# Graph kernel, edge sort and filter stage: 12 filter steps, in place of 8, per iteration of the third piece's ranking loop, and the groups' bucket table from one compare and one product with ones

## The chip, the cores and the metric

One core of one Trainium2 chip runs the whole program. The metric is the device time of one execution in microseconds (us); lower is better. Times are given as the median of the runs shown, and the trace is of one profiled execution. Engines are named as in the profile: PE (TensorE matmul), PEld (its weight loads), DVE (VectorE), ACT (ScalarE), POOL (GpSimd), SP (SyncE, which here only issues DMAs).

## The reference

Two layers, each a graph part and a feed-forward part, on 6250 nodes of 512 values and 100000 edges. Only the first graph part matters here. For every edge it needs a "filter", an expansion of 20 edge features:

```python
h = shifted_softplus(f_ij @ Wf1 + bf1)
W = (h @ Wf2 + bf2) * rcut_ij[:, None]
...
x_ij = jnp.concatenate([m_s, m_v, m_w, m_t], axis=1)
agg = jax.ops.segment_sum(x_ij, idx_i, num_segments=n)
```

In the call `idx_i` is `src`, which is in random order, so the kernel first sorts the edges by the node that they are summed into.

## The kernel before, in words

The program is a row of stages, each a block with one instruction stream per engine: `sort_and_filter` (from the start to about 1.3 ms), `edge_sums`, `node_layers`, `neighbour_sums`, `experts`. The change touches `sort_and_filter` alone.

**What that stage computes.** Each of the 128 partitions holds 784 edges (`COLS`). An edge's target node belongs to one of 49 buckets of 128 nodes (`NB`; a 50th takes the padding). The stage counts the edges of each bucket, gives each bucket whole groups of 256 rows in the tensor `rows` (440 groups, `NG`), computes for each edge its place in there (`pos`), and scatters to that place a row of 520 values: the edge's filter (512 values) and some words. `first[b]` is the number of the first group of bucket b.

**Ranking (DVE).** The places are worked out in three pieces of 112, 224 and 448 columns (`PIECES`). For a piece the DVE runs a loop of 5 iterations (`NBKT // 10`) with 5 pairs of buckets each. A pair is two compares (L626), two scans (L631), two products (L635), two copies of one column (L638) and two additions to `pos` (L641). When a piece is done, L650 writes its places and raises `placed`, for which ACT's `words` waits: 7, 14 and 28 iterations' worth. So the first two pieces serve 21 iterations, that is 84 steps, of the scatter loop below.

**Filter steps (all engines).** A step makes the filters of 4 columns of edges, and the stage has 196 of them, numbered n. PE's `quad` does for step n: wait for `h_ok` (h of step n), four filters (each a bf16 bias product L384 and a float32 product L385 into one of four PSUM banks), between the first and the second one the hidden layer of step n+2 (L379), and between the second and the third one the transposes of step n+3 (L373). ACT does softplus in three operations (L465, L468, L471) and `send` (L489), one for each filter, from PSUM to `stage`. DVE's `filter_step(n)` splits features in every second step (L544, L545), then makes h of step n+1 (`add_softplus`, L584), then copies the transposed features (L612), which waits for PE's transposes in step n (`turned >= n + 4`). h and the hidden layer have two buffers. POOL scatters: one indirect DMA (L361) for each column, so four for each step. `stage` has two halves of 8 columns; ACT's `words` (L480 to L482) waits until the 8 scatters that last read its half have landed.

**What sets the order around the change.** DVE is one stream, in program order, and its filter steps are woven by hand into its other work: none in piece 1, `per = 4` for each iteration of piece 2 (20 steps, 0 to 19), `per = 8` in piece 3 (40 steps, 20 to 59), then 24 (60 to 83) between the 48 operations of a table of the groups' buckets (L659), and 12 more (84 to 95) by themselves. From step 96 on (`EMB0 = 24` iterations of four) the steps are woven with the embedding of the nodes (`embed_pair`, PE L393 and L399), two steps for each of 49 tiles.

**The table.** `bkt_f[1 + g]` is the bucket of group g: the number of buckets b from 1 to 48 with `g >= first[b]`. Before, each b is one DVE operation over 440 elements (L659, `is_ge` with `first[b]`, then add). Behind it stand nine operations that turn it into the tables of the next stage (L667 to L675).

Of the kernel before, what the change touches and what calls it, by code (L numbers as in the profile page):

```python
# [14 lines left out]
ALU = mybir.AluOpType  # L15
# [8 lines left out]
P = 128  # L24
# [107 lines left out]
def sort_and_filter(nc, io, shared):  # L132

    with ExitStack() as ctx:
        m = Space(nc, ctx, "p1")
        const = m.sb("const", [P, C_END])
        bkt_f = m.sb("bkt_f", [P, NG + 1])
        ident = const[:, C_ID:C_ID + P]
        rec = m.sb("rec", [P, COLS, REC])
        ints = m.sb("ints", [P, 2 * COLS], I32)  # L140
# [226 lines left out]
        @block.tensor  # L367
        def _(pe):
            def turn(n, u):

                pe.wait_ge(split_ok, n // 2 + 1 if isinstance(n, int) else 2 * n[0] + n[1] // 2 + 1)
                for c in range(4):
                    mm = nc.tensor.transpose(ps_f[:, c * P:(c + 1) * P].bitcast(F32R),  # L373
                                             split[:, u // 2, 4 * (u % 2) + c].rearrange("p a b w -> p (a b w)"), ident_r[:])
                mm.then_inc(turned, 1)

            def hidden(n, k):
                pe.wait_ge(fT_ok, n + 1)
                nc.tensor.matmul(ps_h[:, k, :], wf1_r[:], fT[:], start=True, stop=True).then_inc(pre_h, 1)  # L379

            def filters(n, k, c):

                pe.wait_ge(sent_ok, ONE + 4 * n + c - 3)
                nc.tensor.matmul(ps_w[:, c, :], ones_h[0:65, :], bias[0:65, :], start=True, stop=False)  # L384
                nc.tensor.matmul(ps_w[:, c, :], h[:, k, c * P:(c + 1) * P], wf2[:],  # L385
                                 start=False, stop=True).then_inc(w_ok, 1)

            def turn_x(t, k):
                pe.wait_ge(xn_ok, t + 1)
                pe.wait_ge(row_ok, ONE + t)  # L390
                for j in range(4):
                    part = xn[:, k, 0:P] if j == 0 else xn[:, k, P + j - 1:D:3]
                    mm = nc.tensor.transpose(ps_x[:, j, :], part, ident)  # L393
                mm.then_inc(x_turned, 1)

            def embed_x(t):
                pe.wait_ge(xT_ok, ONE + t + 1)
                for j in range(4):
                    mm = nc.tensor.matmul(ps_x[:, j, :], xT[:, j, :], (w_s if j == 0 else w_v)[:], start=True, stop=True)  # L399
                mm.then_inc(embedded, 1)  # L400

            def quad(i, u, more_h=True, more_t=True):

                n = 4 * i + u
                pe.wait_ge(h_ok, n + 1)
                filters(n, u % 2, 0)
                if more_h:
                    hidden(n + 2, u % 2)
                filters(n, u % 2, 1)
                if more_t:  # L410
                    turn((i, u + 3), (u + 3) % 4)
                filters(n, u % 2, 2)
                filters(n, u % 2, 3)

            pe.wait_ge(ready, 3)
            pe.wait_ge(loaded, 48)
            pe.wait_ge(w_loaded, 16 * 8)
            pe.wait_ge(wf1_ok, 1)
            turn(0, 0)
            hidden(0, 0)  # L420
            turn(1, 1)
            hidden(1, 1)
            turn(2, 2)
            pe.wait_ge(counted, 1)
            nc.tensor.matmul(ps_w[:, 0, 0:64], const[:, C_TRI:C_TRI + P], count[:], start=True, stop=True)
            nc.tensor.matmul(ps_w[:, 1, 0:64], ones[:], count[:], start=True, stop=True).then_inc(summed, 1)
            pe.wait_ge(scaled, 1)
            pe.wait_ge(bias_ok, 1)
            pe.wait_ge(starts_ok, 1)
            with pe.Fori(0, EMB0) as i:  # L430
                for u in range(4):
                    quad(i, u)
            with pe.Fori(EMB0, NB - 1) as i:
                for u in range(4):
                    t = 2 * i - 2 * EMB0 + u // 2
                    if u % 2 == 0:
                        turn_x(t, u // 2)
                    else:
                        embed_x(t)
                    quad(i, u)  # L440
            turn_x(NB - 1, 0)
            for u in range(4):
                quad(NB - 1, u, u < 2, u < 1)
                if u == 0:
                    embed_x(NB - 1)
# [83 lines left out]
        def _(dve):  # L529
# [22 lines left out]
            with dve.Fori(0, NBKT // 5) as b5:  # L552
                link.enter(b5, 5)
                for k in range(5):
                    link.n += 1
                    if k >= 2:
# [20 lines left out]
            nc.vector.tensor_scalar(blank_f[:, NB:NB + 1], first[:, NB:NB + 1], 1.0, None, ALU.add)  # L577
            link(nc.vector.tensor_scalar(blank_f[:, NB + 1:], const[:, C_GRP + 2:C_GRP + 2 + N_SPARE], first[:, NB:NB + 1],
                                         float(NG_ROWS - 1), ALU.add, ALU.min))
            nc.vector.tensor_copy(blank_i[:], blank_f[:]).then_inc(starts_ok, 1)  # L580

            def add_softplus(n, k):
# [31 lines left out]
            done, steps = 0, 0  # L614
            for w, size in enumerate(PIECES):
                cols = slice(done, done + size)
                per = (0, 4, 8)[w]
                links = per // 2
                with dve.Fori(0, NBKT // 10) as b10:
                    if links:  # L620
                        link.enter(b10, links)
                    for pair in range(5):
                        base = (w * (NBKT // 2) + 5 * b10 + pair) * 10
                        at = [ds(10 * b10 + 2 * pair + k, 1) for k in range(2)]
                        for k in range(2):
                            nc.vector.tensor_scalar(match2[:, k, 0:size], bucket[:, cols],  # L626
                                                    const[:, ds(C_BKT + 10 * b10 + 2 * pair + k, 1)], None,
                                                    ALU.is_equal).then_inc(link_s, 1)
                        for k in range(2):
                            dve.wait_ge(link_s, base + 1 + k)  # L630
                            nc.vector.tensor_tensor_scan(place2[:, k, 0:size], match2[:, k, 0:size], zero[:, 0:size],  # L631
                                                         before[:, at[k]], ALU.add, ALU.add).then_inc(link_s, 1)
                        for k in range(2):
                            dve.wait_ge(link_s, base + 3 + k)
                            nc.vector.tensor_tensor(match2[:, k, 0:size], place2[:, k, 0:size], match2[:, k, 0:size],  # L635
                                                    ALU.mult).then_inc(link_s, 1)
                        for k in range(2):
                            nc.vector.tensor_copy(before[:, at[k]], place2[:, k, size - 1:size]).then_inc(link_s, 1)  # L638
                        for k in range(2):
                            dve.wait_ge(link_s, base + 8 + k)  # L640
                            nc.vector.tensor_tensor(pos[:, cols], pos[:, cols], match2[:, k, 0:size],  # L641
                                                    ALU.add).then_inc(link_s, 1)
                        dve.wait_ge(link_s, base + 10)
                        for step in range(pair * per // 5, (pair + 1) * per // 5):
                            filter_step(steps + per * b10 + step, step % 4, steps // 4 + per // 4 * b10 + step // 4)
                    if links:
                        link.leave(NBKT // 10)
                if w == 0:
                    unit_vectors()
                nc.vector.tensor_copy(rec[:, cols, R_PLACE].bitcast(U32), pos[:, cols]).then_inc(placed, size // 16)  # L650
                done += size
                steps += per * (NBKT // 10)

            nc.vector.tensor_copy(shared["const"][:], const[:, 0:C_KEPT])
            link(nc.vector.memset(bkt_f[:], 0.0))
            with dve.Fori(0, (NB - 1) // 8) as b8:
                link.enter(b8, 10)
                for k in range(8):
                    link(nc.vector.scalar_tensor_tensor(out=bkt_f[:, 1:], in0=const[:, C_GRP:C_GRP + NG],  # L659
                                                        scalar=first[:, ds(8 * b8 + k + 1, 1)], in1=bkt_f[:, 1:],  # L660
                                                        op0=ALU.is_ge, op1=ALU.add))
                    if k % 2 == 1:
                        filter_step(steps + 4 * b8 + k // 2, k // 2, steps // 4 + b8)
                link.leave((NB - 1) // 8)
            steps += 4 * ((NB - 1) // 8)
            bkt_i, keep, slot_i, out_i, last_i = (shared[k] for k in ("bkt_i", "keep", "slot_i", "out_i", "last_i"))
            link(nc.vector.tensor_copy(bkt_i[:], bkt_f[:]))  # L667
            link(nc.vector.memset(keep[:], 0.0))
# [1485 lines left out]
```

## Time and profile before

| | us |
|---|---|
| median of 3 runs (lowest, highest) | 6045.26 (6043.62, 6047.65) |
| profiled execution, its own time | 6043.78 |
| its span in the trace | 6042.0 |
| piece 3 of the ranking: first compare starts, L650 starts | 273.42, 517.49 |
| copy L612 of step 79, of step 95, of step 96 | 618.27, 703.56, 714.38 |
| busy over the whole span: PE, DVE, POOL, ACT | 4875.7, 3814.0, 3246.1, 2626.7 |

The start of one DVE operation, the copy L612, marks each filter step, since there is one for each step up to 192. Step 19 is the last in piece 2, step 59 the last in piece 3.

### The profile page before, as it was taken

The page shows a single profiled execution, that of the slowest core. Times are in us where ns is not written, and L with a number is a line of the kernel's source. Part 1 is how long each engine was busy: PE and PEld are TensorE (multiplying, and loading weights), DVE is VectorE, ACT ScalarE, POOL GpSimd, SP SyncE. Part 2 cuts the span into 40 slices and gives each one's busy share as a digit, 9 for nine tenths or more (in the row PEclk, how much of TensorE's full clock was granted, in tenths as well). Part 3 has the DMA queues.
Part 4 walks back from the last instruction along what each step waited for, and adds up shares of the span by engine and source line. Part 5 has one row for each costly group of instructions (what it writes and reads, how often), then busy time and mean ns, then how long its engine had stood idle before and what let it go on. Part 6 is the DMA issues. An engine that isn't in the chain of part 4 may idle for free. (4 is left out here: it accounts for less than half of the span.)

```text
span 6042.0 us, 102768 instructions
## 1 busy us (share of the span) xinstructions
PE 4875.7 (81%) x24229; PEld 3274.9 (54%) x24230; DVE 3814.0 (63%) x6903; ACT 2626.7 (43%) x6588; POOL 3246.1 (54%) x3698
## 2 busy tenths in 40 slices
PE   0889999979999999999996677777777777249970
PEld 0434455558888888888885444322222226226640
DVE  8987566658888888888885666455555544412224
ACT  1677877756666666666663333100000001012220
POOL 1677777767677777676672000277777770320016
PEclk7999999989999999999998789899999995569995
DMA  6555677767777777777777234267777772243337
GB/s 260 217 204 226 247 275 278 276 218 253 254 253 254 252 253 254 254 252 253 253 248 252 87 133 150 94 209 209 209 209 209 209 189 62 95 167 115 115 114 230
DMA packets 402789, 1252.40 MB, mean 207 GB/s; under 512 B 64748, under 2 KB 78272, under 8 KB 401856
## 3 DMA queue, kind: packets, MB, share of 16 engines
q0 software_dynamic: 219200, 721.66, 36.7%
q1 hardware_dynamic: 120192, 296.02, 13.5%
q10 hardware_dynamic: 63360, 234.32, 12.0%
q8 instruction: 12, 0.20, 0.0%
q14 instruction: 25, 0.20, 0.0%
HBM read 843.99 MB, written 407.76 MB: 207 GB/s over the span
## 5 line engine op out<-in xcount | busy, mean ns | idle before, releaser
L1472 POOL DMA_INDIRECT p_got<-table_b,p_index x880 | 836.5, 951 | 926.1 <-ACT p_index L1462 652.4
L824 POOL DMA_INDIRECT p_got<-table_a,p_words x880 | 911.7, 1036 | 588.3 <-DMA p_words<-rows 281.5
L1500 PE MATMUL p_ps_a<-p_got,p_hot 128*128 128x512 f32 x1760 | 833.1, 618 | 305.0 <-DMA p_got<-table_b,p_index 219.8
L361 POOL DMA_INDIRECT rows<-p_stage,p_index x784 | 808.4, 1031 | 410.7 <-issue 341.2
L852 PEld LDWEIGHTS p_ps_a<-p_hot,p_m 128*128 128x128 f32 x5280 | 728.9, 192 | 232.9 <-issue 0.6
L887 ACT ACTIVATE p_hot<-p_hot,p_words 128x128 f32<-128x128 f32 x2640 | 820.1, 389 | 14.4
L385 PE MATMUL p_ps_w<-p_wf,p_h 128*128 128x512 f32 x1568 | 819.1, 603 | 0.0
L937 DVE SCALAR_TENSOR_TENSOR p_sums<-p_sums,edge_keep,p_ps_a 128x1024 f32 x441 | 564.7, 1280 | 348.0 <-PE p_ps_a L855 346.6
L1500 PEld LDWEIGHTS p_ps_a<-p_got,p_hot 128*128 128x128 f32 x1760 | 325.4, 194 | 812.4 <-issue 740.1
L855 PE MATMUL p_ps_a<-p_hot,p_m 128*128 128x128 f32 x5280 | 734.5, 276 | 0.0
L852 PE MATMUL p_ps_a<-p_hot,p_m 128*128 128x128 f32 x5280 | 732.3, 275 | 0.0
L849 PE MATMUL p_ps_a<-p_hot,p_m 128*128 128x384 f32 x1760 | 714.5, 488 | 0.0
L855 PEld LDWEIGHTS p_ps_a<-p_hot,p_m 128*128 128x128 f32 x5280 | 661.6, 192 | 0.0
L489 ACT ACTIVATE p_stage<-p_ps_w,p_stage 128x512 f32<-128x512 f32 x784 | 535.1, 684 | 236.2 <-PE p_ps_w L385 217.7
L1523 DVE TENSOR_TENSOR all_acc<-all_acc,p_ps_a 128x512 f32 x441 | 303.3, 688 | 474.2 <-PE p_ps_a L1500 362.2
L882 ACT ACTIVATE p_apart<-all_const,p_words 128x128 f32<-128x128 f32 x880 | 305.5, 394 | 592.3 <-PE p_ps_a L855 471.7
L1466 ACT CAST p_index<-p_kept_i 128x4 uint32 x216 | 41.8, 193 | 1059.3 <-DMA p_got<-table_b,p_index 1059.3
L384 PE MATMUL p_ps_w<-p_bias,p_ones_h 65*128 65x512 bf16 x784 | 308.9, 394 | 139.4 <-DVE p_h L584 128.9
L926 DVE TENSOR_TENSOR p_m<-p_got,p_words 128x768 f32<-128x768 f32 x440 | 420.7, 956 | 0.0
L927 DVE TENSOR_TENSOR p_m<-p_got,p_words 128x768 f32<-128x768 f32 x440 | 418.2, 951 | 0.0
L385 PEld LDWEIGHTS p_ps_w<-p_wf,p_h 128*128 128x128 f32 x1568 | 311.2, 198 | 105.0 <-issue 81.3
L848 PE MATMUL p_ps_a<-p_hot,p_m 128*128 128x128 f32 x1760 | 341.3, 276 | 9.8 <-DVE p_m L927 9.8
(297 smaller groups left out, 7225.5 us busy)
## 6 DMA issues: line engine op xcount, KB each, us to landing
p_words<-rows ACTq DMA_DIRECT2D x440, 520.0 KB, 4.0
rows<-p_zeros SPq DMA_DIRECT2D x98, 520.0 KB, 2.7
packed<-p_zeros SPq DMA_DIRECT2D x53, 512.0 KB, 7.7
p5b_rows<-packed SPq DMA_DIRECT2D x106, 256.0 KB, 2.6
results<-p5b_y SPq DMA_DIRECT2D x106, 256.0 KB, 2.0
agg<-p_sums SPq DMA_DIRECT2D x49, 512.0 KB
p_agg<-agg SPq DMA_DIRECT2D x49, 512.0 KB, 4.8
p_got<-table_a,p_words POOLq DMA_INDIRECT x880
```

The lines of the kernel that those rows point to most:

```text
L361: nc.gpsimd.indirect_dma_start(out=io["rows"], out_offset=bass.IndirectOffsetOnAxis(ap=index[:, k, c:c + 1], axis=0), in_=stage[:, k, c, : ...
L385: nc.tensor.matmul(ps_w[:, c, :], h[:, k, c * P:(c + 1) * P], wf2[:], start=False, stop=True).then_inc(w_ok, 1)
L489: nc.scalar.mul(stage[:, k, at, 0:D], ps_w[:, c, :], stage[:, k, at, W_CUT:W_CUT + 1]).then_inc(sent_ok, 1)
L824: nc.gpsimd.indirect_dma_start(out=got[:, u, c, :], out_offset=None, in_=io["table_a"], in_offset=bass.IndirectOffsetOnAxis(ap=words[:, u, ...
L849: nc.tensor.matmul(A[:, P:512], m02[:, u, c, 1, :], hot[:, u, c, 1:4, :].rearrange("p k n -> p (k n)"), start=False, stop=last, skip_group ...
L852: nc.tensor.matmul(B[:, 0:P], m1[:, u, c, k, :], hot[:, u, c, 1 + k, :], start=first and k == 0, stop=False, skip_group_check=True)
L855: mm = nc.tensor.matmul(B[:, (k + 1) * P:(k + 2) * P], m3[:, u, c, k, :], one, start=False, stop=last and k == 2, skip_group_check=True)
L887: last = nc.scalar.mul(hot[:, u, c, 1 + k, :], hot[:, u, c, 0, :], words[:, u, c, W_Y + k:W_Y + k + 1])
L926: nc.vector.tensor_tensor(m1[:, u], v, W[0], ALU.mult)
L937: nc.vector.scalar_tensor_tensor(out=total, in0=total, scalar=keep[:, ds(entry, 1)], in1=ps_a[:, k].rearrange("p b n -> p (b n)"), op0=ALU ...
L1472: nc.gpsimd.indirect_dma_start(out=got[:, k, c, :], out_offset=None, in_=io["table_b"], in_offset=bass.IndirectOffsetOnAxis(ap=index[:, k, ...
L1500: nc.tensor.matmul(ps_a[:, g, :], hot[:, u % 2, c, :], got[:, u, c, :], start=(c % 2 == 0), stop=(c % 2 == 1)).then_inc(spent, 1)
```

## The change

`per` of the third piece goes from 8 to 12, so that the loop holds 60 filter steps (20 to 79) in place of 40. A step index counts on from there, and the loop of plain steps behind the table, `(4 * EMB0 - steps) // 4` iterations, takes what is left up to 95: 16 steps (80 to 95) in place of 12. The 48 table operations and the loop around them, with its 24 steps, go away.

In their place partition b works out for its own bucket, soon after `first` is known, whether group g is at or behind `first[b]`: the identity picks `first[b]` onto partition b (`own_first`, `own[:, 0]`), a difference of two columns of the triangular constant gives 1 for the partitions 1 to 48 and 0 for the others (`own[:, 1]`), and one compare and product over 440 elements gives `begun`. PE sums `begun` over the partitions by a product with a matrix of ones into the first bank of `ps_x`, which nothing else uses before step 96, and the DVE copies it to `bkt_f` behind piece 3.

```diff
+        begun = m.sb("begun", [P, NG], BF16)
+        own_first = m.sb("own_first", [P, 64])
+        own = m.sb("own", [P, 2])
...
             pe.wait_ge(starts_ok, 1)
+            nc.tensor.matmul(ps_x[:].rearrange("p k n -> p (k n)")[:, 0:NG], ones_h[:], begun[:], start=True, stop=True)\
+              .then_inc(summed, 1)
             with pe.Fori(0, EMB0) as i:
...
+            link(nc.vector.tensor_tensor(own_first[:], first[:], ident[:, 0:64], ALU.mult))
+            link(nc.vector.tensor_reduce(own[:, 0:1], own_first[:], AX.X, ALU.add))
+            link(nc.vector.tensor_tensor(own[:, 1:2], const[:, C_TRI + NB:C_TRI + NB + 1], const[:, C_TRI + 1:C_TRI + 2],
+                                         ALU.subtract))
+            nc.vector.tensor_scalar(begun[:], const[:, C_GRP:C_GRP + NG], own[:, 0:1], own[:, 1:2], ALU.is_ge, ALU.mult)
             nc.vector.tensor_copy(blank_i[:], blank_f[:]).then_inc(starts_ok, 1)
...
-                per = (0, 4, 8)[w]
+                per = (0, 4, 12)[w]
...
             link(nc.vector.memset(bkt_f[:], 0.0))
-            with dve.Fori(0, (NB - 1) // 8) as b8:
-                link.enter(b8, 10)
-                for k in range(8):
-                    link(nc.vector.scalar_tensor_tensor(out=bkt_f[:, 1:], in0=const[:, C_GRP:C_GRP + NG],
-                                                        scalar=first[:, ds(8 * b8 + k + 1, 1)], in1=bkt_f[:, 1:],
-                                                        op0=ALU.is_ge, op1=ALU.add))
-                    if k % 2 == 1:
-                        filter_step(steps + 4 * b8 + k // 2, k // 2, steps // 4 + b8)
-                link.leave((NB - 1) // 8)
-            steps += 4 * ((NB - 1) // 8)
+            dve.wait_ge(summed, 2)
+            link(nc.vector.tensor_copy(bkt_f[:, 1:], ps_x[:].rearrange("p k n -> p (k n)")[:, 0:NG]))
```

On DVE's queue, in the loop of piece 3, this stands before between the first pair of an iteration and the second one (`p_h` is h, `p_fT` the transposed features, L626 the next pair's first compare):

```order
L545 TENSOR_TENSOR p_split<-p_feat,p_split 128x8x64
L607 ISA
L583 REGISTER_ALU
L584 SCALAR_TENSOR_TENSOR p_h<-p_ps_h,p_soft 128x512
L610 REGISTER_ALU
L611 REGISTER_ALU
L612 CAST p_fT<-p_ps_f 128x512
L626 ISA
L626 TENSOR_SCALAR p_sorting<-p_bucket,p_const 128x448
```

and this with the change, whose line numbers are 10 higher:

```order
L550 TENSOR_TENSOR p_split<-p_feat,p_split 128x8x64
L617 ISA
L593 REGISTER_ALU
L594 SCALAR_TENSOR_TENSOR p_h<-p_ps_h,p_soft 128x512
L620 REGISTER_ALU
L621 REGISTER_ALU
L622 CAST p_fT<-p_ps_f 128x512
L617 ISA
L594 SCALAR_TENSOR_TENSOR p_h<-p_ps_h,p_soft 128x512
L620 REGISTER_ALU
L622 CAST p_fT<-p_ps_f 128x512
L636 ISA
```

A second step has moved ahead of the next pair. Before, the five pairs of an iteration are followed by 1, 2, 1, 2 and 2 steps; now by 2, 2, 3, 2 and 3.

Behind piece 3, on the same queue, the table begins like this before, with a filter step (L544 to L612) behind every second operation of it:

```order
L650 CAST p_rec<-p_pos 128x448
L654 COPY all_const<-p_const 128x256
L655 MEMSET p_bkt_f 128x441
L656 UNCONDITIONAL_BRANCH
L656 ISA
L659 SCALAR_TENSOR_TENSOR p_bkt_f<-p_const,p_first,p_bkt_f 128x440
L83 ISA
L659 ISA
L659 SCALAR_TENSOR_TENSOR p_bkt_f<-p_const,p_first,p_bkt_f 128x440
L83 REGISTER_ALU
L540 ISA
L542 ISA
```

and with the change:

```order
L660 CAST p_rec<-p_pos 128x448
L664 COPY all_const<-p_const 128x256
L665 MEMSET p_bkt_f 128x441
L667 COPY p_bkt_f<-p_ps_x 128x440
L669 CAST all_bkt_i<-p_bkt_f 128x441
L670 MEMSET edge_keep 128x441
L671 TENSOR_TENSOR edge_keep<-p_bkt_f 128x439
L672 TENSOR_SCALAR edge_slot_i<-all_bkt_i 128x441
L673 TENSOR_SCALAR p_bkt_f<-p_bkt_f 128x441
L674 TENSOR_SCALAR p_bkt_f<-p_bkt_f 128x441
L675 CAST edge_out_i<-p_bkt_f 128x441
L676 TENSOR_SCALAR p_blank_f<-p_first 128x49
```

The nine operations behind the table, which stood 24 steps later, now follow the places of piece 3 at once, and 13 operations stand in one row between two filter steps.

## Rows read from the trace of the kernel before

**Rows 1.** Busy us by stretch: PE, PEld, DVE, ACT, POOL; granted clock, DMA share, GB/s

```profile
155.00:275.00 120.00, 104.58 (x327) 49.56 (x327) 111.97 (x293) 83.69 (x162) 75.09 (x76) 0.89 0.56 213
277.00:517.00 240.00, 203.74 (x665) 94.16 (x664) 200.17 (x365) 171.89 (x331) 175.54 (x158) 0.96 0.54 206
520.00:575.00 55.00, 55.00 (x197) 26.91 (x195) 35.91 (x58) 48.41 (x94) 42.14 (x41) 1.00 0.64 241
646.00:703.00 57.00, 52.41 (x183) 24.78 (x184) 18.95 (x33) 47.44 (x92) 41.61 (x44) 1.00 0.67 252
720.00:1240.00 520.00, 520.00 (x2158) 290.83 (x2157) 342.62 (x814) 413.52 (x798) 381.10 (x376) 1.00 0.74 273
```

**Rows 2.** Timeline of DVE, piece 3 begins and ends, steps 19 and 59

```profile
272.48 0.68 DVE L612 CAST p_fT<-p_ps_f 128x512 fp32r<-128x512 f32 x1
...
273.42 0.78 DVE L626 TENSOR_SCALAR p_sorting<-p_bucket,p_const 128x448 f32<-128x448 f32 x2
...
516.88 0.69 DVE L612 CAST p_fT<-p_ps_f 128x512 fp32r<-128x512 f32 x1 [1.84 <-PE p_ps_f L373]
517.49 0.64 DVE L650 CAST p_rec<-p_pos 128x448 uint32<-128x448 f32 x1
```

**Rows 3.** Timeline around 281 to 291 us: steps 20 to 22, and PE's start

```profile
280.75 0.68 DVE L612 CAST p_fT<-p_ps_f 128x512 fp32r<-128x512 f32 x1
280.97 0.39 PE L384 MATMUL p_ps_w<-p_bias,p_ones_h 65*128 65x512 bf16 x1 [2.00 <-DVE p_h L584]
287.57 0.68 DVE L612 CAST p_fT<-p_ps_f 128x512 fp32r<-128x512 f32 x1
290.69 0.69 DVE L612 CAST p_fT<-p_ps_f 128x512 fp32r<-128x512 f32 x1 [0.78 <-PE p_ps_f L373]
```

**Rows 4.** Timeline of DVE, steps 79 and 95

```profile
617.66 0.69 DVE L584 SCALAR_TENSOR_TENSOR p_h<-p_ps_h,p_soft 128x512 f32<-128x512 f32 x1 [3.65 <-ACT p_soft L471]
618.27 0.68 DVE L612 CAST p_fT<-p_ps_f 128x512 fp32r<-128x512 f32 x1
...
703.56 0.68 DVE L612 CAST p_fT<-p_ps_f 128x512 fp32r<-128x512 f32 x1
```

**Rows 5.** POOL's scatters alone, busy us by stretch (count), clock, DMA share, GB/s

```profile
277.00:517.00 240.00, 175.54 (x158) 0.96 0.54 206
517.00:577.00 60.00, 45.63 (x46) 1.00 0.64 243
577.00:643.00 66.00, 51.03 (x50) 1.00 0.63 237
643.00:704.00 61.00, 44.56 (x46) 1.00 0.66 249
277.00:704.00 427.00, 316.75 (x298) 0.98 0.59 222
```

**Rows 6.** Timeline of POOL in piece 3: a gap, and a scatter lengthened

```profile
309.93 0.96 POOL L361 DMA_INDIRECT rows<-p_stage,p_index  x1 [0.30 <-issue]
314.03 1.62 POOL L361 DMA_INDIRECT rows<-p_stage,p_index  x1 [3.13 <-ACT p_stage L489]
```

**Rows 7.** DVE operations of 0 to 1400 us: busy us, mean ns, idle before

```profile
L659 DVE SCALAR_TENSOR_TENSOR p_bkt_f<-p_const,p_first,p_bkt_f 128x440 f32<-128x440 f32 x48 | 32.4, 675 | 3.8 <-DVE p_bkt_f L659 1.5 <-DVE p_bkt_f L655 0.3
L626 DVE TENSOR_SCALAR p_sorting<-p_bucket,p_const 128x448 f32<-128x448 f32 x50 | 21.0, 461 | 0.0
```

**Rows 8.** Timeline of DVE: chain behind the counts, and behind the table

```profile
70.47 0.24 DVE L578 TENSOR_SCALAR p_blank_f<-p_const,p_first 128x48 f32<-128x48 f32 x1
70.74 0.21 DVE L580 CAST p_blank_i<-p_blank_f 128x98 int32<-128x98 f32 x1
...
640.02 0.44 DVE L667 CAST all_bkt_i<-p_bkt_f 128x441 int32<-128x441 f32 x1
...
644.38 0.43 DVE L544 CAST p_split<-p_feat 128x512 fp32r<-128x512 f32 x1 [0.36 <-DVE edge_last_i L675]
```

**Rows 9.** Waits of PE from 0 to 160 us: total, times, longest

```profile
PE p_ps_w L384 <- DVE p_h L584: 79.9, 2, 76.5
```

## The prediction

> **What bounds the kernel now.** I read busy time by stretch first, then the DVE's timeline by filter steps, then POOL by itself. The stretch in question is 272 to 704 us, steps 20 to 95; behind it a step's copies run on at the pace of the embedding, where PE is busy 520.0 us of 520 [rows 1]. That stage and all later ones depend on the sort stage only through its end, so what steps 20 to 95 gain or lose should reach the end of the span unchanged.
>
> Piece 3 of the ranking runs from 273.42 to 517.49 us [rows 2]. No engine is full in it: DVE has 200.17 of 240 us, PE 203.74, POOL 175.54, and the granted clock is 0.96 in place of 1.00 [rows 1]. The limit is a cycle between DVE and PE. While DVE ranks a pair of buckets it makes no h; PE can do one and a half steps on what it has and then stands: PE had been idle for 2.00 us when h came and it started at 280.97 [rows 3]. From one copy L612 to the next takes 6.82 us with a pair between them (280.75 to 287.57) and 3.12 us without one, where the copy waits for PE's transposes [rows 3]. With a pair and a split of features it takes 7.93 us: 272.48 to 280.75, less the 0.34 us from 273.08 to 273.42 that L650 takes there [rows 2, 3]. PE by itself needs 4.75 us a step: full from 520 to 575 us, it did 197 instructions, 17 to a step, so 11.6 steps in 55.0 us [rows 1]. The 40 steps of piece 3 took 516.88 - 272.48 = 244.4 us, 6.1 a step [rows 2].
>
> Behind piece 3 the limit changes. Step 79's h waited 3.65 us for ACT [rows 4], PE is busy 52.41 of 57 us at full clock, DVE only 18.95 [rows 1]; what is full is **POOL**. Its account, from 277 to 704 us [rows 5], with the 0.30 us that stand ahead of every scatter [rows 6]: 298 scatters, 316.75 us busy, 298 x 0.30 = 89.4 us of issue, so idle is 427 - 316.75 - 89.4 = 20.9 us. Of that, 240 - 175.54 - 158 x 0.30 = 17.1 us lie in piece 3, 0.6 in 517 to 577, none in 577 to 643 and 2.6 in 643 to 704. POOL is never far from full: this is the most that a better weave can give while POOL's own work stays as it is.
>
> A plain scatter takes 0.96 us [rows 6], with its issue 1.26, so 5.04 a step. But POOL's work isn't quite constant. In piece 3 it is 175.54 - 158 x 0.96 = 23.9 us above plain, 0.96 us for each of 25 pairs; a scatter beside a pair takes up to 1.62 us and more [rows 6]. From 517 to 643 us, beside the table, it is 45.63 + 51.03 - 96 x 0.96 = 4.5 us above, from 643 to 704 only 0.4 [rows 5]. So DVE operations on two operands of SBUF seem to lengthen a scatter that they meet.
>
> **The change, part by part.** *Longer loop of piece 3.* It gets 20 more steps with the same 25 pairs. By the cycle of DVE and PE one iteration of 12 steps is three copies behind a pair with a split (7.93 each), two behind a pair without one (6.82), five at 3.12 and two third steps at PE's own pace (4.75): 23.8 + 13.6 + 15.6 + 9.5 = 62.5 us, or 312.6 for five. POOL wants for the same 12 steps 48 x 1.26 + 5 x 0.96 = 65.3 us, 326 for five. Before, the same sums favoured POOL: 244.4 / 5 = 48.9 against 32 x 1.26 + 4.8 = 45.1, and the difference of 3.8 an iteration, 19 in all, is about the idle time of 17.1 us. **So with the change POOL becomes the bound inside piece 3 too**, and the sum has to be made on POOL.
>
> *Idle of POOL.* 20.9 us before. Afterwards it can only come from uneven delivery and from landings: ACT's `words` waits until a half of `stage` has landed. The nearest rows are 2.6 us in 61 (643 to 704) and nothing in 66 (577 to 643) [rows 5]; the far end is that all of it stays. I take 2.6 as it stands and 4.4 for piece 3, 7 together, since POOL needs an iteration or two to fall behind far enough that a pair's stall on PE (about 7.93 - 1.5 x 4.75 = 0.8 us) no longer reaches it. Gain 13.9 us, bounds 0 and 20.9.
>
> *The table.* Its 48 operations (32.4 us of DVE [rows 7]) stood under steps that waited for PE or POOL, so their time on DVE is worth nothing; their cover is the wait of h for ACT, and it lasts. What goes with them is the lengthening of scatters: 4.5 us less the 0.8 that 126 us without them would show at the rate of the last 61. Gain 3.7 us, bounds 0 and 4.5.
>
> *More scatters beside pairs.* POOL is now under way for all of a pair rather than for 93% of it (17.1 idle in 240): 25 x 0.96 x 0.07 = 1.8 us lost; bounds 0 and, if the extra goes with the scatters in the loop (240 for 158) and not with the pairs, 12.
>
> *Four operations more behind the counts* (a product and a sum over 64 columns, one over a single column, one over 440), and one of them is longer than its neighbours. From L578 to L580 is 0.27 us [rows 8], which I take for each of the first two, 0.2 for the third, 0.46 for the last (L626, 448 columns [rows 7]): 1.2 us. DVE is busy 111.97 of 120 us in the second piece [rows 1], and everything waits for its first places, so this is on the path; the clears that wait for `starts_ok` on SP move with it. Lost 1.2, bounds 0.8 and 2.
>
> *Product with ones* on PE: one matmul of 440 columns, in a stretch in which PE waits up to 76.5 us for h [rows 9]. Nothing; its cover is all of piece 1. The memory `ps_x` that it fills is free until step 96.
>
> *Thirteen operations in a row behind piece 3.* 517.49 to 518.96 and 640.02 to 644.38 [rows 2, 8] with a copy of 0.7 between them: some 6.4 us, then 2 more to h, against the one and a half steps (7.1 us) that PE has. PE stalls about 1.3 us, but POOL has by then up to 8 filled columns (10 us) ahead of it. Nothing; without that cover 1.3.
>
> *Steps 80 to 95* run at POOL's pace as before (85.3 us from 618.27 to 703.56 [rows 4]).
>
> Sum: -13.9 - 3.7 + 1.8 + 1.2 = -14.6, with both ends of the stretch equally far ahead of POOL. The profiled execution's 6043.8 becomes 6029; the median of the runs shown is 1.5 above it (6045.3), so I forecast **6030 us**.
>
> [...]
>
> **The rivals.**
> 1. *POOL is not stretched as its rows say* and the cycle of DVE and PE sets the pace: piece 3 takes 312.6 us, so step 79 comes at 273.4 + 1.2 + 312.6 = 587.2, 31 us sooner than 618.27, and 16 steps at 4.75 and 1.3 of stall take 77.3 in place of 85.3. About -38, 6007 us. Against it: POOL's account without idle from 577 to 643.
> 2. *The idle time stays, or the scatters are lengthened in proportion.* Pairs still make POOL wait now and then, or 12 us are lost beside pairs. The first gives -14.6 + 13.9, the second -14.6 + 12 - 1.8: 6041 to 6045. For it: gaps like that of 3.13 us [rows 6] come from pairs, and there are as many pairs as before.
> 3. *POOL waits at every pair with a split* (slower). The two bounds add where the buffers between them are short: POOL's stall makes ACT wait for a landing, PE finishes late, DVE then starts its pair late, and PE's standing at the end of that pair reaches POOL again. 15 such pairs with a gap of 3.13 - 0.30 = 2.8 us are 42 us, with 2.6 behind: 23.7 more than before, less 3.7, plus 3.0: +23, 6068 us. It decides from 21.6 us of idle on, 0.76 for each of 25 pairs. Against it: POOL has up to ten microseconds of filled columns when it is the bound.
>
> **How the numbers follow.** A measurement of this kernel can tell about 0.2%, 12.1 us, from no change. The forecast's case has 0.72; with 0 to 14 us of idle time it spans 6023 to 6038. Rival 1 has 0.07, rival 2 0.12, rival 3 0.09. The range leaves out rival 1 and rival 3: 6017 to 6045, with room for a smaller extra beside pairs. Faster by over 0.2% needs less than 9.5 us of idle time: 0.52 of the first case, and rival 1: 0.59. Within 0.2%: 0.20 and rival 2: 0.32. Slower: 0.09.
>
> **What would show it.** First compare of piece 3 some 1.2 us later; piece 3 about 326 us long (from 244), step 79 at about 604, step 95 at about 689; POOL idle for 7 us or less from 277 to 690, with 25 us above plain; scatters behind piece 3 within 1 us above plain; granted clock at 1.00 in piece 3; in piece 3 h waits for ACT, and ACT's `words` for landings. If step 79 comes before 595, POOL was not the bound; if POOL shows 15 us of idle time or more, the buffers between it and DVE were too short; if step 95 is earlier by 14 us and the end isn't, the embedding gave it back.

## The result, and the profile after

| | before | changed |
|---|---|---|
| median of 17 runs, us | 6046.34 | 6034.85 |
| ratio, 95% interval | | 0.998 (0.9973 to 0.9987) |
| span of the profiled execution | 6042.0 | 6033.2 |
| step 19 to step 95 (copies L612, L622) | 272.48 to 703.56: 431.1 | 273.49 to 693.16: 419.7 |

The change is faster by 0.2%, 8 to 16 us; 11.5 us by the medians. Of that the trace shows 10.4 us at step 95, and the rest of the sort stage and all later stages are as they were.

POOL's scatters by stretch, of the changed kernel; the first stretch is piece 3 and the second one the rest up to step 95 (busy us and count, granted clock, DMA share, GB/s):

```profile
276.00:608.00 332.00, 255.28 (x235) 0.97 0.59 224
608.00:693.00 85.00, 63.49 (x65) 0.98 0.65 245
```

Read as the rows of before were [rows 5], these give an account in three parts: plain scatters with their issue, 1.26 us each; time above plain (what scatters last beyond 0.96 us), busy - 0.96 x count; idle, length - busy - 0.30 x count. In piece 3 now 29.7 us above plain and 6.2 idle (before 23.9 and 17.1); behind it 1.1 and 2.0 (before 4.9 and 3.2).

The two ends of piece 3 on DVE. First the copy of step 19 and the first compare; then the copy of step 79 (608.05), the last of the loop, and what follows it up to the copy of step 80 (616.72):

```profile
273.49 0.68 DVE L622 CAST p_fT<-p_ps_f 128x512 fp32r<-128x512 f32 x1
...
274.43 0.78 DVE L636 TENSOR_SCALAR p_sorting<-p_bucket,p_const 128x448 f32<-128x448 f32 x2
```

```profile
607.44 0.69 DVE L594 SCALAR_TENSOR_TENSOR p_h<-p_ps_h,p_soft 128x512 f32<-128x512 f32 x1 [4.71 <-ACT p_soft L476]
608.05 0.68 DVE L622 CAST p_fT<-p_ps_f 128x512 fp32r<-128x512 f32 x1
608.65 0.62 DVE L660 CAST p_rec<-p_pos 128x448 uint32<-128x448 f32 x1
...
614.36 0.19 DVE L677 CAST edge_last_i<-p_blank_f 128x49 int32<-128x49 f32 x1
...
616.72 0.68 DVE L622 CAST p_fT<-p_ps_f 128x512 fp32r<-128x512 f32 x1
```

Piece 3 takes 608.65 - 274.43 = 334.2 us in place of 244.1, with 20 steps more in it. Inside the loop DVE's h now waits for ACT, and ACT for scatters to land; in the loop before there is neither wait. PE's wait for h, the mark of the cycle of DVE and PE, shrinks though there are 20 more steps. Before, from 277 to 517 us (total, times, longest):

```profile
PE p_ps_w L384 <- DVE p_h L584: 34.8, 19, 3.0
```

and now, from 277 to 609 us:

```profile
DVE p_h L594 <- ACT p_soft L476: 43.5, 24, 5.8
ACT p_stage L485 <- DMA rows<-p_stage,p_index: 38.3, 22, 4.1
DVE p_fT L622 <- PE p_ps_f L376: 34.8, 26, 3.5
PE p_ps_w L387 <- DVE p_h L594: 19.3, 13, 2.2
```

That is the sign of POOL as the bound: `words` (L485) can't refill a half of `stage` before POOL has sent it off, `send` and softplus queue behind `words`, and DVE's h behind softplus.

The four operations added behind the counts (L585 to L589), and the L590 that they hold up:

```profile
70.84 0.22 DVE L585 TENSOR_TENSOR p_own_first<-p_first,p_const 128x64 f32<-128x64 f32 x1
71.10 0.22 DVE L586 TENSOR_REDUCE p_own<-p_own_first 128x1 f32<-128x64 f32 x1
71.36 0.16 DVE L587 TENSOR_TENSOR p_own<-p_const 128x1 f32<-128x1 f32 x1
71.55 0.51 DVE L589 TENSOR_SCALAR p_begun<-p_const,p_own 128x440 bf16<-128x440 f32 x1
71.97 0.21 DVE L590 CAST p_blank_i<-p_blank_f 128x98 int32<-128x98 f32 x1
```

They take 71.97 - 70.84 = 1.1 us. The copy of step 19 comes 1.0 us later than before.

The end of the stage, at POOL's first gather of the next one:

```profile
1280.16 0.99 POOL L826 DMA_INDIRECT p_got<-table_a,p_words  x1 [20.14 <-DMA p_words<-rows]
```

Before, the same row stood at 1290.82, so in this trace the gain of step 95 arrives whole (10.7 us). From there to the end the changed kernel's profiled execution takes 1.9 us more, which is of the size by which executions of one kernel differ.

### The profile page after: what moved, and what is told of

It is laid out like the page before. It is cut to its first block and busy times, and to the rows that moved or that the text cites. A ratio compares the mean times of both kernels' runs of the same rounds, so it can differ in the third digit from the quotient of the medians.

```text
span 6033.2 us, 102615 instructions
## 1 busy us (share of the span) xinstructions
PE 4876.8 (81%) x24230; PEld 3277.6 (54%) x24231; DVE 3782.8 (63%) x6860; ACT 2627.9 (44%) x6588; POOL 3259.0 (54%) x3698
```

## The experiments

Theory 1: POOL's scatters set the pace of steps 20 to 95, and the change gains what it removes from POOL's idle time and from the time above plain. Theory 2: DVE, or the cycle between DVE and PE, is short, and the gain comes from DVE's work or from moving steps. The account is made for each kernel in the same way, from the rows of POOL by stretch, "idle" and "above" in piece 3 / behind it up to step 95:

| kernel | idle | above plain | step 19 to 95 | median, ratio (interval) |
|---|---|---|---|---|
| before | 17.1 / 3.2 | 23.9 / 4.9 | 431.1 | |
| changed | 6.2 / 2.0 | 29.7 / 1.1 | 419.7 | 6034.9, 0.998 (0.9973 to 0.9987) |
| after_again | 4.3 / 2.0 | 32.3 / 0.1 | 419.8 | 6030.3, 0.9978 (0.9968 to 0.9988) |
| table_only | 17.2 / 4.3 | 23.2 / 1.1 | 426.9 | 6038.8, 0.999 (0.9981 to 0.9999) |
| weave_only | 5.8 / 2.0 | 30.1 / 5.3 | 422.7 | 6041.0, 0.9994 (0.9985 to 1.0003) |
| mid12 | 4.7 / 2.0 | 23.9 / 0.4 | 411.5 | 6026.1, 0.9972 (0.9961 to 0.9982) |
| mid12_again | 4.9 / 2.0 | 25.7 / 0.1 | 415.0 | 6025.3, 0.9968 (0.9956 to 0.998) |
| mid8 | 4.4 / 2.8 | 30.4 / 0.2 | 419.4 | 6025.0, 0.9972 (0.9962 to 0.9983) |
| psum12 | 8.2 / 2.6 | 22.4 / 0.5 | 415.8 | 6024.6, 0.997 (0.9958 to 0.9981) |
| psum12_again | 8.1 / 2.4 | 21.6 / 0.4 | 415.7 | 6026.2, 0.9968 (0.9956 to 0.998) |
| mid_psum12 | 4.9 / 2.3 | 27.7 / -0.2 | 416.4 | 6026.1, 0.997 (0.9959 to 0.9981) |

The rows of POOL for six of these kernels, in the order table_only, weave_only, mid12, mid8, psum12, mid_psum12:

```profile
276.00:518.00 242.00, 176.81 (x160) 0.95 0.54 206
518.00:701.00 183.00, 136.45 (x141) 0.99 0.66 248
```

```profile
276.00:608.00 332.00, 255.74 (x235) 0.98 0.59 224
608.00:696.00 88.00, 66.77 (x64) 1.00 0.61 234
```

```profile
276.00:602.00 326.00, 250.46 (x236) 0.97 0.61 229
602.00:685.00 83.00, 61.81 (x64) 0.98 0.67 249
```

```profile
276.00:506.00 230.00, 179.15 (x155) 0.96 0.56 214
506.00:693.00 187.00, 140.38 (x146) 0.99 0.65 247
```

```profile
277.00:605.00 328.00, 248.97 (x236) 0.98 0.60 227
605.00:690.00 85.00, 62.93 (x65) 0.98 0.65 244
```

```profile
278.00:608.00 330.00, 254.30 (x236) 0.97 0.60 226
608.00:692.00 84.00, 62.23 (x65) 0.98 0.66 247
```

The whole time of these kernels moves by some microseconds from run to run, so an interval spans 8 to 15 us. The time from step 19 to step 95 is sharper: the changed kernel's two traces differ there by 0.1 us, those of psum12 too, those of mid12 by 3.5. It leaves out what happens before step 19, which comes at 273.49 us in the changed kernel and at 276.61 in after_again; no run tells why.

**table_only**, the product table alone; its edit against the changed kernel:

```diff
-                per = (0, 4, 12)[w]
+                per = (0, 4, 8)[w]
```

> The product table alone, third piece as before (8 steps an iteration), 36 plain steps behind it. Theory 1 (POOL's scatters set the pace of steps 20 to 95, and the weave gains by filling POOL's idle time): POOL's idle time in piece 3 stays near 17 us, the scatters behind piece 3 are no longer lengthened (4 us), the four operations behind the counts cost 1 us: 2 to 4 us faster than before, about 6043. Theory 2 (DVE's work is what is short, and the 32 us that the old table took of it are the gain): 8 us faster or more, 6038 or less.

Measured 6038.8; from step 19 to step 95 4.2 us less than before. The idle time in piece 3 is untouched (17.2), and behind it the time above plain falls from 4.9 to 1.1, as theory 1 had it. The median lies beyond what theory 1 gave and short of theory 2, with an interval of 0.6 to 11.5 us of gain that holds both; the trace decides. DVE's 32 us of table work brought nothing by themselves: the 3.8 us less above plain are nearly all of the 4.2, and step 95's h waits 4.53 us for ACT here too.

**weave_only**, the longer loop with the old table among the 16 steps left; its edit against the kernel before:

```diff
-                per = (0, 4, 8)[w]
+                per = (0, 4, 12)[w]
...
-            with dve.Fori(0, (NB - 1) // 8) as b8:
-                link.enter(b8, 10)
-                for k in range(8):
+            with dve.Fori(0, (NB - 1) // 12) as b8:
+                link.enter(b8, 14)
+                for k in range(12):
...
-                    if k % 2 == 1:
+                    if k % 3 == 2:
```

> 12 steps an iteration in the third piece, but the old table of 48 operations, now woven with the 16 steps left (one behind every third operation). Theory 1: POOL's idle time in piece 3 falls from 17 to some 7 us, the scatters beside the table stay lengthened by 4 us: 7 to 10 us faster than before, about 6038. Theory 2: DVE has as much to do as before and nothing is gained: 6044 to 6048.

Idle time in piece 3 falls to 5.8 us, the table's lengthening stays (5.3 behind piece 3), and from step 19 to step 95 it takes 8.4 us less: what theory 1 gave. The median is only 3.9 us below before, short of the 7 to 10 expected, and its interval reaches past no change. The reason is in the trace: the nine operations behind the table now stand right ahead of the chain that begins the embedding, so that step 96 follows step 95 by 14.9 us and not by 10.8, and POOL's first gather of the next stage comes at 1287.26, only 3.6 us earlier than before. On DVE:

```profile
695.88 0.68 DVE L612 CAST p_fT<-p_ps_f 128x512 fp32r<-128x512 f32 x1
696.48 0.38 DVE L667 CAST all_bkt_i<-p_bkt_f 128x441 int32<-128x441 f32 x1
...
700.06 0.27 DVE L675 CAST edge_last_i<-p_blank_f 128x49 int32<-128x49 f32 x1
700.36 1.28 DVE L683 BATCH_NORM_STATS2 p_stats<-p_xt 128x6 f32<-128x512 f32 x2
...
704.86 1.21 DVE L701 TENSOR_SCALAR p_sorting<-p_xt,p_mv,p_small 128x512 f32<-128x512 f32 x2
```

So the two parts add up from step 19 to 95 (4.2 + 8.4 = 12.6 against 11.4 together), and the product table has a second use: without 48 operations to weave, 16 plain steps lie between its nine followers and the embedding.

**slow_before and slow_after**, the same small copy on POOL behind every fourth scatter of steps 20 to 95, in the kernel before and in the changed one:

```diff
                        for c in range(4 * quad, 4 * quad + 4):
                            nc.gpsimd.indirect_dma_start(...)
+                        if slowed:
+                            link(nc.gpsimd.tensor_copy(wf1_hi[:], wf1[:]))
...
+            for lo, hi, slowed in ((0, 5, False), (5, EMB0, True), (EMB0, NB, False)):
```

> The kernel before with a small copy of 128x128 elements on POOL behind every fourth scatter of steps 20 to 95 (76 copies, some 0.45 us each with its wait, 34 us in all). Theory 1: POOL has 20.9 us of idle time there to hide them in, so the time rises by 15 to 25 us, to about 6066. Theory 2 (POOL isn't the bound in the third piece, and the cycle between DVE and PE is): it rises only by what the steps behind the third piece take, 36 of 76, at most 16 us, and the same in slow_after.

> The changed kernel with the same 76 copies on POOL. Theory 1: it has only 8.7 us of idle time left, so the time rises by 27 to 34 us over the changed kernel, and the two slowed kernels end within 4 us of each other: the change's gain of 11 us is mostly gone. Theory 2: the rise is the same as in slow_before and the gain of 11 us stays.

The copy costs more than the 0.45 us expected. In slow_after:

```profile
404.21 0.96 POOL L364 DMA_INDIRECT rows<-p_stage,p_index  x1 [0.30 <-issue]
405.18 0.40 POOL L368 CAST p_wf_hi<-p_wf 128x128 fp32r<-128x128 f32 x1
406.47 1.21 POOL L364 DMA_INDIRECT rows<-p_stage,p_index  x1 [0.89 <-POOL p_wf_hi L368]
```

From 405.17, the end of one scatter, to the next at 406.47 is 1.30 us in place of 0.30: 1.0 us for each, 76 us for 76. So neither kernel could hide as much of it as expected. The medians are 6109.5 and 6103.8, 5.7 us apart where at most 4 was expected, with ratios whose intervals overlap (1.0094 to 1.0124, 1.0081 to 1.0111), so the times alone don't show how much of the gain is left. Step 95 does. The end of piece 3 and step 95 in slow_before, then step 95 in slow_after:

```profile
542.04 0.65 DVE L660 CAST p_rec<-p_pos 128x448 uint32<-128x448 f32 x1
...
768.72 0.68 DVE L622 CAST p_fT<-p_ps_f 128x512 fp32r<-128x512 f32 x1
```

```profile
767.74 0.68 DVE L632 CAST p_fT<-p_ps_f 128x512 fp32r<-128x512 f32 x1
```

The kernel before got later by 65.2 us at step 95, so it hid 11 of 76; the changed one got later by 74.6 and hid 1. Their distance there shrinks from 10.4 to 1.0 us. With POOL full in both, the weave and the table are worth next to nothing at step 95: the gain was POOL's idle time, and the lengthening that the table saved (3.8 us) is outweighed by what the longer loop adds (5.8). It was idle in piece 3 above all: with some 40 copies in it, piece 3 of slow_before ends only 24.6 us later than before (542.04 for 517.49), so it hid about 15 of its 17.1 us. Theory 2 is out: it allowed a rise of the copies behind piece 3 alone, 36 us at 1.0 each, and it is 65.2. The pair also speaks against another rival, that the landing of the scatters, and not POOL's issuing of them, sets the pace of the changed kernel: copies on POOL would then have been hidden, and 1 us of 76 was.

**mid12 and mid8**, the first of a pair's steps put between its scans and its products, in the changed kernel and in table_only. It is done where a pair has more than one step: all 25 pairs of mid12, but only 15 of mid8:

```diff
+                        here = list(range(pair * per // 5, (pair + 1) * per // 5))
+                        inside = here[:1] if w == 2 and len(here) > 1 else []
...
+                        for step in inside:
+                            filter_step(steps + per * b10 + step, step % 4, steps // 4 + per // 4 * b10 + step // 4)
                        for k in range(2):
                            dve.wait_ge(link_s, base + 3 + k)
...
-                        for step in range(pair * per // 5, (pair + 1) * per // 5):
+                        for step in here[len(inside):]:
```

> The changed kernel, with the first of the two or three steps of a pair moved between the pair's scans and its products, so that DVE never ranks for more than some 3 us in a row. Theory 1 (what is left to gain by weaving is POOL's idle time): of the 8.7 us of idle time, the part in piece 3 (6.4) falls to 2 or less: 3 to 6 us faster than the changed kernel, about 6030. Theory 2 (the cycle of DVE and PE still sets the pace in piece 3): PE no longer stands at each pair, 62.5 us an iteration fall to 57, and piece 3 gets 20 us shorter or more: 6015 or less.

> Product table, 8 steps an iteration as before, and the first of two steps inside the pair. Theory 1: POOL's idle time in piece 3 falls from 17 to some 5 us although the loop is as it was, and the scatters beside pairs are lengthened as in the changed kernel: about 6031, as mid12. Theory 2: the steps have to leave the plain stretch for the loop, so it stays near table_only, 6039.

mid12's idle time in piece 3 falls only from 6.2 to 4.7 us, not to the 2 or less expected. mid8 settles what the weave was good for. With 8 steps an iteration, as before, its idle time in piece 3 falls from table_only's 17.2 to 4.4 us, and it is as fast as the changed kernel from step 19 to 95 (419.4). Moving steps out of the plain stretch isn't needed; not starving POOL is. Theory 2 is out on both counts: mid8 doesn't stay at table_only, and mid12 isn't at 6015. But mid12 gained more than idle time, 8.2 us from step 19 to 95: it has 5.8 us less above plain in piece 3 than the changed kernel (23.9 against 29.7), and it was run again.

**psum12**, one of the two scans of a pair writing to PSUM, with the sum of `begun` copied out behind piece 1:

```diff
+                place = [ps_x[:].rearrange("p k n -> p (k n)")[:, 0:size] if w == 2 else place2[:, 0, 0:size],
+                         place2[:, 1, 0:size]]
...
-                            nc.vector.tensor_tensor_scan(place2[:, k, 0:size], match2[:, k, 0:size], zero[:, 0:size],
+                            nc.vector.tensor_tensor_scan(place[k], match2[:, k, 0:size], zero[:, 0:size],
...
-                            nc.vector.tensor_tensor(match2[:, k, 0:size], place2[:, k, 0:size], match2[:, k, 0:size],
+                            nc.vector.tensor_tensor(match2[:, k, 0:size], place[k], match2[:, k, 0:size],
```

> The changed kernel, with one of the two scans of each pair of piece 3 writing its places to PSUM (the bank of the groups' product, whose sum is copied out behind piece 1 instead), so that one product of the two has one input in SBUF and one in PSUM. Theory 1 with the lengthening of scatters due to products and scans on two operands of SBUF: POOL's time above plain scatters falls from 32 us by 6 to 12, and the end comes as much earlier: 6023 to 6029. Rival: the lengthening comes from something else beside the pair (the order of the queue, DMA traffic), it stays at 32 us, and the time at 6035.

The time above plain in piece 3 falls from 29.7 to 22.4 us, and from step 19 to 95 it takes 3.9 us less, since the idle time is 2.0 higher. One of the two products now has one operand in SBUF and the other in PSUM, and the scatters get shorter. The same scan's output moves too; which of the two operations does it is read below from the single scatters.

**mid_psum12**, both edits.

> Both edits, mid12 and psum12. If idle time and lengthening are the two separate terms of POOL's account, the gains add up: 9 to 17 us faster than the changed kernel, 6018 to 6026. If either was only the other one seen twice, it is no faster than the better of the two.

6026.1 us, ratio 0.997 (0.9959 to 0.9981), and 416.4 us from step 19 to 95: no faster than the better of the two, so they don't add up. Its account says where the gain went: the idle time is as low as mid12's (4.9), but the time above plain in piece 3 is 27.7 us, where mid12 has 23.9 and psum12 22.4. The operand in PSUM is there and the lengthening stays.

**after_again, mid12_again and psum12_again**, on one chip together:

> The changed kernel itself, on one chip with the next two, to compare them with it. POOL's idle time from step 19 to step 95 near 9 us and its time above plain scatters near 32 us, as in its first trace; 10 us faster than the kernel before.

> The kernel of mid12 once more. Its first trace had 6.4 us less above plain scatters than the changed kernel and 1.7 less of idle time, though only the idle time was meant to fall. If the first is due to where the scatters fall beside the scans and products, it comes back in this trace (25 to 28 us above plain) and the kernel is 5 to 9 us faster than the changed one beside it; if it was chance, the trace shows 30 us or more and it is 2 us faster.

> The kernel of psum12 once more. If the operand in PSUM shortens the scatters, its time above plain is again near 25 us, where after_again shows 32, and it is some 5 us faster than after_again; if not, both are alike.

After_again's idle time from step 19 on was 6.3 us, a little less than the near 9 expected. psum12's lower time above plain came back (21.6 against 32.3 in piece 3), mid12's as well (25.7), so neither was chance, and both are 4 to 5 us below the changed kernel beside them (6025.3 and 6026.2 against 6030.3) and 4 to 8 us below it from step 19 to 95. The intervals of the ratios overlap, so that the two beat the changed kernel rests on the traces and on medians that agree in both sets of runs.

**Where the lengthening comes from**, read from the single scatters of piece 3 in the same traces. A scatter is lengthened by the scan or product that is under way when the scatter starts, and by about what is left of it; additions cost less, at most 0.19 us in the changed kernel and 0.42 in psum12. The two scans of a pair start 1.06 us apart. In the changed kernel the scatters that start in the first 0.35 us of a pair's first scan are lengthened by 0.79 to 0.81 us, those from 0.35 to 0.8 us by 0.39 to 0.45, those from 0.8 to 1.06 us by at most 0.10. A scatter that was already under way when the operation began is spared: in mid12 22 scatters started 0.3 to 0.9 us ahead of a pair's first product, and none of them is lengthened. The scatters that start in the first 0.3 us of a pair's first product show what the operand in PSUM does. There are 18 in the changed kernel, lengthened by 0.71 us on average, and 16 in after_again with 0.69; there are 19 in psum12 and 21 in psum12_again, and not one of them is lengthened. A product and the scatter behind its start, in the changed kernel:

```profile
410.74 1.14 DVE L645 TENSOR_TENSOR p_sorting<-p_sorting 128x448 f32<-128x448 f32 x2
410.86 1.85 POOL L364 DMA_INDIRECT rows<-p_stage,p_index  x1 [0.30 <-issue]
```

and in psum12:

```profile
408.52 0.60 DVE L647 TENSOR_TENSOR p_sorting<-p_ps_x,p_sorting 128x448 f32<-128x448 f32 x1
408.63 0.96 POOL L364 DMA_INDIRECT rows<-p_stage,p_index  x1 [0.30 <-issue]
409.03 0.61 DVE L647 TENSOR_TENSOR p_sorting<-p_sorting 128x448 f32<-128x448 f32 x1
```

The scan that now writes to PSUM still lengthens a scatter that starts early in it (8 in psum12, by 0.75 to 0.81 us), so it is the product's operand and not the scan's output. The lengthening of piece 3 by the operation in which the scatter starts (us, with the number of scatters; the sums differ by about 1 us from the table above, since they are taken scatter by scatter):

| kernel | scans | products | additions | anywhere else |
|---|---|---|---|---|
| before | 8.1 (19) | 10.8 (20) | 2.8 (25) | 2.1 |
| changed | 9.4 (23) | 13.5 (19) | 2.6 (24) | 4.5 |
| after_again | 13.8 (25) | 11.1 (16) | 2.4 (25) | 5.1 |
| mid12 | 10.7 (25) | 6.5 (23) | 3.5 (25) | 4.3 |
| mid8 | 13.9 (24) | 10.6 (21) | 2.9 (25) | 2.7 |
| psum12 | 12.6 (24) | 0.0 (21) | 7.9 (24) | 3.1 |
| mid_psum12 | 13.2 (24) | 4.7 (22) | 4.8 (24) | 5.1 |

This answers two questions of the runs above. mid12 saves on the products: with a step ahead of them only 1 scatter starts in the first 0.3 us of a pair's products, where the changed kernel has 18. mid8 has 12 there, 8 of them in the ten pairs that have no step inside, and its scans cost more, 13.9 us for 9.4; so 8 steps an iteration save nothing. And in mid_psum12 only 5 scatters start in the first 0.3 us of the products, so the operand in PSUM has little left to save. The pattern is read from traces, one or two for each kernel; no run moves the scatters alone. What puts them where they fall stays open.

## Why the prediction was right, and where it missed

Forecast 6030, measured 6034.9, in the range; "faster", with 0.59, for a gain of 0.2%.

- **POOL as the bound in piece 3** was right, and it carries the forecast: the cycle of DVE and PE alone (rival 1, 6007) would have given piece 3 312.6 us, POOL's account 326, and it took 334.2. The slowed pair and mid8 show it by experiment.
- **Idle of POOL**, 20.9 to 7: 20.3 by the two stretches, it fell to 8.2 (6.3 in the second trace). Right to within 2 us.
- **The table**, 3.7: 4.9 to 1.1 behind piece 3 in table_only, 3.8. Right, and nothing came of DVE's time, as said.
- **More scatters beside pairs** is the term that was mis-sized: 1.8 us lost was said, and it is 5.8 (23.9 to 29.7) or 8.4 in the second trace; weave_only has 6.2. I scaled it with the share of time in which POOL is under way, and by count that was right: 39 scatters started in a pair's scans and products before and 42 now, 8% more, worth 1.5 us. What was missed is more of two kinds. They start earlier in the products (18 in the first 0.3 us of them, 12 before), so each is lengthened more (0.48 us on average over scans and products before, 0.55 now, 0.61 in the second trace), 2.5 us in the first trace; and 2.4 us more are lost beside other operations than scans, products and additions, such as the splits of the 20 added steps. mid8, with as few scatters in the loop as before, reaches the same sum (30.4) beside scans and products alone (24.5 us, 45 scatters) once its gaps are gone, so the extra there goes with the filled gaps and not with 240 scatters in the loop; the bound of 12 us, in proportion to those, wasn't reached.
- **The four operations**, 1.2: 1.1. **The product with ones**: nothing seen, PE waited ahead of it and behind it. **Thirteen operations in a row**: the next copy comes 8.7 us after step 79's, and POOL shows no idle time for it (2.0 us in all behind piece 3, 3.2 before the change), so the cover held.
- **Sum**: -14.6 forecast at the end; at step 95 -10.4. The mis-sized term alone is 4.0 of the distance of 4.2. The idle time, which fell by 12.1 in place of 13.9, adds 1.8, and 1.3 the other way stay unassigned, the length of one scatter: so close an agreement of 4.0 and 4.2 is in part luck. From 6045.3 the sum gives 6030.7, which was written as 6030. Rival 1's own terms give -39 and not -38.
- **Granted clock at 1.00 in piece 3** was said, and it was 0.97. PE wasn't the bound, so it cost nothing that the account shows.
- Of the rivals, the second half of rival 2, the lengthened scatters, came closest: it happened in part, with 5.8 us for 12. Rival 3 did not occur, and step 79 at 608 us (604 said) rules out rival 1 (587); step 95 came at 693, with 689 said.

## What to carry to other kernels

Before weighing a better weave, make the account of the engine that is fullest over the whole stretch, in plain work, lengthened work and idle time: filling the idle time is what a weave can be counted on for, however much work it moves off another engine's path. The lengthened work can go either way with the placement, by about half of the gain (5.8 us lost here, and won back in mid12), so give it a term with a range of its own. If a stall of a few microseconds starves the engine that is full, splitting the stalling work in two does as much as moving steps to it.

## What the runs showed of the hardware

- An indirect DMA of 128 rows on POOL takes 0.96 us and up to 1.86 beside DVE's ranking operations. With one of each pair's place vectors in PSUM, the time above plain fell from 30 to 32 us to 22 over the same 25 pairs. That agrees in kind with the rule of the Trainium skill, "SBUF — State Buffer", section "Who interferes with whom", by which VectorE operations with both inputs in SBUF contend with GpSimd's reads.
- The order of starts decides. A scatter that started 0.3 to 0.9 us ahead of a pair's first product kept its 0.96 us (22 of 22 in mid12); one that started in the first 0.3 us of that product took 0.71 us more on average (18 in the changed kernel), and none more where the product read PSUM (19 in psum12).
- A small copy on POOL whose end POOL itself waits for costs 1.0 us between two scatters in the rows shown, though it is busy for 0.40.
